# Cross-attention on one core: the output's projection put ahead of the queries' projection, with their PSUM banks exchanged

### What does this kernel compute?

```python
q = _heads(hidden_states @ to_q_w)
k = _heads(ehs_txt @ to_k_w)
v = _heads(ehs_txt @ to_v_w)
s = einsum('bhqd,bhkd->bhqk', q, k) / sqrt(32)
p = softmax(s, axis=-1)
out = _merge(einsum('bhqk,bhkd->bhqd', p, v))
out = out @ to_out_w + to_out_b
out = out + hidden_states
```

### What was edited?

From iteration 6 on (`SWAP`), TensorE's list is `attend(u)`, `scores(u + 2)`, `output(u - 5)`, `queries(u + 3)`. The outputs 1 to 31 are made in bank 5 (`VBANK + 1`) and the queries of the units from 9 on in bank 0. VectorE reads the output after the two `shift` steps of the same iteration, and no longer at the start of the next one. The waits follow the banks: the queries wait for the first `shift` to have read bank 0, the output waits for the attention to have been copied out, the scores and the output of `LATE - 3` wait for the queries to have been copied, and `attend` waits for the output to have been read.

```diff
+        SWAP = 6
+        def out_bank(j):
+            return VBANK + 1 if SWAP <= j + G < UNITS - 3 else OBANK
+        def query_bank(u):
+            return SBANK if SWAP <= u - 3 else QBANK
...
             def move_queries(u):
                 act.wait_ge(q_ready, u + 1)
-                nc.scalar.activation(q_s[:, u % 2, :], psum[:, QBANK, :], ACT.Copy).then_inc(q_moved, 1)
+                nc.scalar.activation(q_s[:, u % 2, :], psum[:, query_bank(u), :], ACT.Copy).then_inc(q_moved, 1)
...
             for u in range(-2, UNITS - 3):
-                if u - 6 >= 0:
-                    output(u - 6, u - 6, OBANK)
+                if u == SWAP:
+                    output(u - 6, u - 6, out_bank(u - 6))
                 if unit(u + 1):
                     transpose(u + 1, 0)
                 for i in range(2):
                     shift(u + 2, i)
+                if u >= SWAP:
+                    output(u - G, u - G, out_bank(u - G))
...
-            output(LATE - 4, LATE - 4, OBANK)
...
             def queries(u):
...
-                project(QBANK, wq_s, g, x_s[b % 2]).then_inc(q_ready, 1)
+                if query_bank(u) == SBANK:
+                    pe.wait_ge(sub_done, 2 * (u - 1) + 1)
+                project(query_bank(u), wq_s, g, x_s[b % 2]).then_inc(q_ready, 1)
...
             def scores(u):
...
+                pe.wait_ge(q_moved, min(u + 1, UNITS))
...
             def attend(u):
...
-                pe.wait_ge(q_moved, min(u + 3, UNITS))
+                if u <= SWAP:
+                    pe.wait_ge(q_moved, u + 3)
+                elif u - G >= 1:
+                    pe.wait_ge(out_done, min(u - G, LATE - 3))
...
             def output(j):
                 if j < LATE - 3:
-                    bank = OBANK
-                    pe.wait_ge(sub_done, 2 * (j + 7) + 1)
+                    bank = out_bank(j)
+                    pe.wait_ge(sub_done, 2 * (j + 7) + 1 if bank == OBANK else 2 * (j + 7))
+                    pe.wait_ge(pv_moved, j + G + 1)
...
                 elif j == LATE - 3:
...
+                    pe.wait_ge(q_moved, UNITS)
...
             for u in range(UNITS - 3):
                 attend(u)
                 scores(u + 2)
+                if u >= SWAP:
+                    output(u - G)
+                    queries(u + 3)
+                    continue
                 queries(u + 3)
```

### What did one profiled run look like?

The page is one execution under the profiler, slowest core; times in us unless marked ns, Lnnn a source line. Parts: engine busy times, 40 slices in busy tenths (PEclk is TensorE's granted clock), DMA queues, the critical chain, the costliest instruction groups (busy, mean ns, idle before and its releaser), DMA issues.

```text
span 462.3 us, 15313 instructions
## 1 busy us (share of the span) xinstructions
PE 455.1 (98%) x6833; PEld 380.0 (82%) x6833; DVE 317.1 (69%) x486; ACT 180.3 (39%) x302; POOL 198.7 (43%) x165
## 2 busy tenths in 40 slices
PE   8999999989999999999999999999999999999997
PEld 8999898878768788878888788878888788887886
DVE  5862273766987777767777677767777677776623
ACT  6864132544733333434343343433344343322300
POOL 3000023665846554465545654455544654344310
PEclk9999999999999999999999999999999999999999
DMA  8994211222733234332433234323442333111513
GB/s 302 368 323 164 59 59 32 78 74 76 246 97 87 91 113 120 94 89 94 128 109 88 69 117 139 93 69 97 126 123 71 89 92 91 57 47 48 179 74 115
DMA packets 32524, 53.02 MB, mean 115 GB/s; under 512 B 5195, under 2 KB 12843, under 8 KB 32427
## 3 DMA queue, kind: packets, MB, share of 16 engines
q1 hardware_dynamic: 32458, 52.05, 35.8%
HBM read 39.96 MB, written 13.70 MB: 116 GB/s over the span
## 4 chain that ended last, share of the span: by engine, by line
PE 95%; DVE 2%; DMA 1%; POOL 1%; ACT 1%; issue 0%; SPq 0%
PE psum L627 59%; PE psum L685 12%; PE psum L662 9%; PE psum L615 8%; PE psum L571 7%; DMA work<-wk 1%; DVE work L488 1%; DVE smax L486 1%; DVE arena L473 1%; POOL arena L338 1%; DVE work L505 0%; ACT arena L375 0%; DVE ssum L494 0%; ACT arena L420 0%; ACT queries L401 0%
## 5 line engine op out<-in xcount | busy, mean ns | idle before, releaser
L627 PE MATMUL psum<-arena 128*128 128x512 f32 (+1 forms) x1215 | 285.5, 391 | 2.2 <-POOL arena L338 1.2
L627 PEld LDWEIGHTS psum<-arena 128*128 128x128 f32 x1215 | 222.7, 188 | 50.8 <-issue 1.9
L326 POOL TENSOR_TENSOR work<-work,ssum 128x616 f32<-128x616 f32 x80 | 97.8, 1227 | 141.1 <-DVE ssum L496 141.1
L505 DVE STREAM_TRANSPOSE work<-work 128x640 f32<-128x640 f32 x80 | 67.1, 840 | 42.3 <-PE psum L685 41.4
L397 ACT ACTIVATE work<-work 128x616 f32<-128x616 f32 x80 | 57.7, 721 | 91.5 <-DVE work L488 91.5
L486 DVE TENSOR_REDUCE smax<-psum 128x8 f32<-128x616 f32 x80 | 63.6, 795 | 22.4 <-PE psum L662 22.4
L332 POOL TENSOR_TENSOR arena<-attention,arena 128x512 fp32r<-128x512 f32 x39 | 50.5, 1295 | 53.5 <-ACT arena L413 53.5
L411 ACT ACTIVATE attention<-psum 128x512 f32<-128x512 f32 x39 | 23.3, 597 | 121.8 <-PE psum L685 121.8
L488 DVE TENSOR_TENSOR work<-psum,smax 128x616 f32<-128x616 f32 x80 | 64.0, 800 | 2.7
L685 PE MATMUL psum<-work,values 32*32 32x128 f32 x3840 | 59.4, 278 | 1.1 <-ACT queries L401 1.1
L494 DVE TENSOR_REDUCE ssum<-work 128x8 f32<-128x616 f32 x80 | 59.9, 749 | 0.0
(11 more groups left out here) (23 smaller groups left out, 123.4 us busy)
## 6 DMA issues: line engine op xcount, KB each, us to landing
xstage<-xT SPq DMA_DIRECT2D x37, 256.0 KB, 4.3
io<-xT SPq DMA_DIRECT2D x35, 256.0 KB, 3.8
outT<-io SPq DMA_DIRECT2D x35, 256.0 KB, 2.8
values<-v_scratch SPq DMA_DIRECT2D x96, 40.0 KB
work<-wk SPq DMA_DIRECT2D x8, 320.0 KB, 4.5
work<-wv SPq DMA_DIRECT2D x8, 320.0 KB, 5.3
work<-ctxT SPq DMA_DIRECT2D x8, 308.0 KB, 4.4
work<-xT SPq DMA_DIRECT2D x8, 256.0 KB, 3.6
```

The lines of the kernel that those rows point to most:

```text
L326: nc.gpsimd.tensor_tensor(p, p, rows8(ssum, i).unsqueeze(3).broadcast_to([P, TT, 2, KEYS]), ALU.mult).then_inc(norm_done, 1)
L505: nc.vector.transpose(pT[:, i, :, :].rearrange("p t n -> p (t n)"), half_prob(u, i)).then_inc(tr_done, 1)
L627: last = nc.tensor.matmul(psum[:, bank, cols], w[:, a, k, m * P:(m + 1) * P], moving[:, c, k, cols], start=(k == 0 and i == 0), stop=(k == ...
```

### What were the times without the change?

| what | value |
|---|---|
| time, median of 3 runs (lowest to highest) | 464.81 us (464.17 to 466.56) |
| the profiled execution: its time, and its span in the profile | 464.32 us, 462.3 us |
| TensorE (PE): busy, share of the span | 455.1 us, 98% |
| VectorE (DVE) | 317.1 us, 69% |
| GpSimd (POOL) | 198.7 us, 43% |
| ScalarE (ACT) | 180.3 us, 39% |
| granted TensorE clock, mean | 1.0 of full speed |
| the chain that ended last: share of TensorE | 95% |
| of it the two projections (the line in `project`) | 59% of the span |
| of it `attend` and `scores` | 12% and 9% of the span |

### Did it help?

New time over old: 1.0564, so slower.

| kernel | median | ratio to the kernel before (95% interval) |
|---|---|---|
| before, timed beside it | 465.54 us | |
| changed | 492.91 us | 1.0564 (1.0496 to 1.0632) |

The change makes the kernel 5.6% slower. Of the four executions of the changed kernel, 489.34 to 498.55 us, the longest was in a slow state and is left out of the ratio, which is therefore not the quotient of the medians. The profiled execution took 489.34 us with a span of 487.4 us, 25.1 us more than the span before of 462.3 us. The page of the changed kernel, of which four lines follow (span; busy time of the TensorE parts and the others; the granted clock in 40 slices; the chain that ended last by engine), shows the same 6,833 matmuls and 52 more instructions.

A forecast was written before the change was run, and what follows sets the result against it. The prediction took TensorE to bound the kernel, at 9.50 us per iteration with no idle time to save. The new order was to add no waits, so nothing gained and nothing lost: 464.8 us, range 463.4 to 466.4 us.

The forecast's parts named there:

- No matmul is removed or shortened: In 31 iterations of TensorE's list, two blocks of 15 matmuls only change places; each takes 9.50 us with no waiting to save.
- The attention's copy: Ahead of the output's projection: the attention must be copied out before 200.46 us, and that copy ends at 200.11.
- the free scores bank: Queries overwrite a scores bank from 203.98 us; the transpose following both shifts starts at 203.69, so the bank is free.
- VectorE's read moves the transpose to 1.9 us ahead of the attention: VectorE's output read, 0.75 us from about 204.05, moves the transpose's end from 204.52 to about 205.6; attention needs it at 207.49.
- The queries' copy with 0.7 us to spare: Tightest point: the queries' 0.58 us copy starts at 207.49, ends near 208.1 to 208.2; scores need it at 208.90.
- nothing gained and nothing lost: Sum over the changed iterations: no waiting to save and none made by the new order, so 464.8 us.
- The strongest way to the other side: Late queries' copy and three further waits cost TensorE some 0.1 us per iteration: 467.9 us; slower by over 0.5%: chance 0.08.

### Why was the prediction wrong?

The main cause: TensorE ran out of instructions. In the changed kernel its sequencer is held ahead of each attention by a semaphore instruction of its own, until VectorE's transpose is done, about 1.75 us ahead of the attention; so the next 16 KB of its program come late. At the same time the store and the loads behind it start 2.51 us ahead of the attention instead of 0.89 us behind its start, and the block comes later still. TensorE stopped 12 times, 13.1 us in all, always at the edge of a block (the stops lie multiples of 256 instructions apart), and went on 1.1 to 1.6 us after a packet of the instruction queue had ended. With nothing but the attention's wait put on its first weight load and the implied wait for the output's read dropped, the changed kernel took 464.11 us instead of 492.91 us, with the traffic as early as before that edit. With nothing but the traffic put back, it took 467.47 us. The kernel before with the early traffic alone took 465.28 us. Both conditions are needed for the full loss.

The later the sequencer is let go ahead of the attention, the more TensorE stood. In the runs whose traffic starts ahead of the attention, it was let go 4.1 us ahead with the attention's wait moved (no stop), 2.4 us in the kernel before with early traffic (no stop), 2.0 us in the old order with an added hold (2.6 us of idle time), 1.7 us in the changed kernel (13.1 us), and 0.5 us in the changed kernel with VectorE's read put back at the start of its list (16.6 us; 497.58 us in all). So undoing the read in mid list did not help: the attention's semaphore also waits for the read, and was then passed later. These runs differ in more than the hold, so this is an order and not a law.

Point by point:

- No matmul is removed or shortened, and an undisturbed iteration takes 9.50 us: right. 19 of the 31 changed iterations take 9.50 to 9.51 us.
- The attention's copy and the free scores bank: right. No wait of TensorE for data was added in the loop.
- VectorE's read moves the transpose to 1.9 us ahead of the attention: right as a time (1.79 us measured), and wrong as harmless. I counted it as spare time for the data. It is also the moment at which TensorE's sequencer is let go, and before the change that came with the queries' copy, 2.48 us ahead (207.49 - 205.01, the end of the copy that begins at 204.43 us and takes 0.58 us).
- The queries' copy with 0.7 us to spare: right (0.71 us measured).
- The step that failed is the sum, "nothing gained and nothing lost". It took waits of TensorE for data as the only thing that the new order could make, and put the later transpose and the added waits at nothing because all of them end in time for the data: the step on VectorE's read asked only whether the transpose is ready for the attention, and not what is let go by it. It left out what the earlier read sets off, namely that the store and the loads start 3.4 us earlier against the attention, and that a wait in an instruction of its own holds TensorE's sequencer. What came in its place are 12 stops with 13.1 us of idle time that no semaphore ends, some 8.8 us of lower clock behind four of them, and about 3 us at their edges: 25.1 us of span.
- The strongest way to the other side was named as a small cost of three more waits and a late copy at each meeting of two blocks, 0.1 us each. No iteration without a stop shows such a cost. With 46 more instructions than the kernel before (15,359 against 15,313), the kernel with the attention's wait moved is not slower than it.

The clock's part was not foreseen because it follows from stops that were not foreseen. The Trainium skill, page "TensorE: Matmul & The Clock Gate", section "HAM oscillation — how this bites in real kernels", describes TensorE falling to half its clock after idle gaps and starting the next work cold. The trace agrees in kind, though not behind every stop: after the stop at 213.8 to 214.8 us the granted clock was 0.81 over the next 8.8 us, it fell behind four of the 12 stops, and it was 1.00 in iterations without a stop.

What is open: no trace here shows the moment at which a block is asked for, only when its packet moves, so that the rule by which TensorE asks is not settled. In the kernel before, the block at the first changed iteration came some 2 us before the semaphore ahead of the attention was passed, which the hold there does not explain. In the old order, early traffic with a held sequencer cost 0.9% (470.08 us) and not 5.6%; the hold ended 0.3 us earlier there, and where the blocks' edges fall in the iteration differs too, and no run here varied either alone. Moving the attention's wait also dropped another wait, and no run parts the two.

### What carries over to other kernels?

In a kernel whose program streams in while it runs, a wait that always ends in time can still cost: where it stood in an instruction of its own, the next block of the program came late. Where an engine is the bound, try to put the wait that ends last on the compute instruction itself, which the program does here by stating it first, and to drop waits that another one implies. When a change moves a store or a load, look at what the engines' instruction queue does in that moment, above all ahead of a stretch of many short instructions (here 256 in 2.5 us).

### What did the runs show of the hardware?

- TensorE went on 1.1 to 1.6 us after the block of its program had landed, in all 32 stops of four kernels.
- Traffic on the data queue went with later blocks: in the changed kernel a block came at 141.6 us, as the early traffic ended, 2.4 us after TensorE's sequencer had passed the semaphore ahead of the attention; with late traffic and empty queues it came 1.4 us after. A block can move in heavy traffic too: one of the kernel before did at 136.35 us, with the data queue at 60.8% of the engines.
- Of several waits ahead of a block of matmuls, the one that the program states first sat on the first weight load, and the others stood in semaphore instructions of their own: with the wait for the transpose stated first, the line of another wait, passed 4.1 us ahead of the attention, took its place there.
- Stops of about 1 us were enough for the granted clock to fall behind some of them: 0.81 over 8.8 us after one of 0.99 us. It did not fall behind each of them; after the stop at 143.93 us the next 30 projection matmuls took 7.09 us, as at full clock.
- The profile lists such a stop as "issue". It is told from other idle time by its place, between two matmuls that have no wait between them and a multiple of 256 instructions from the next such stop, and by a packet of the instruction queue that lands shortly before it ends.
